# Leaving out the products with a zero matrix ahead of the first convolution of an audio tower

### Which function is being tuned?

```python
def reference(x, ...):
    h = relu(einsum('blfd,fd,fdk->blk', windows(x, 8), filt, W_k) + b_k)   # 248 x 64 per sequence
    h = h + attention(layernorm(h), ...)      # projections, a scan over the tokens, norm, gate, W_o
    h = h + experts(layernorm(h), ...)        # router, top 2 of 8, gelu(xn @ W1[e]) @ W2[e], weighted
    return h
```

### What was edited?

The two calls of `keep_warm` ahead of the first convolution, the function itself and its two constants are taken out. The two waits at the same place stay, and so does everything else.

```diff
-WARM_COLS = 1344
-LATE_WARM_COLS = 512
...
-            def keep_warm(columns):
-
-                for at in range(0, columns, 2 * P):
-                    n = min(2 * P, columns - at)
-                    mm(bank(0, 0)[:, 2 * P:2 * P + n], zeros[:, 0:P], zeros[:, 0:n], start=True, stop=True)
-
...
             pe.wait_ge(zeroed, 1)
-            keep_warm(WARM_COLS)
             pe.wait_ge(first_loaded, 16)
-            keep_warm(LATE_WARM_COLS)
             conv(0, 2, range(0, 3))
             conv(0, 0, range(0, 2))
```

### What does the profiler show before the change?

The page is one execution under the profiler, slowest core; times in us unless marked ns, Lnnn a source line. Parts: engine busy times, 40 slices in busy tenths (PEclk is TensorE's granted clock), DMA queues, the critical chain, the costliest instruction groups (busy, mean ns, idle before and its releaser), DMA issues.

```text
span 157.4 us, 6352 instructions; the slowest of 8 cores (155.9 to 157.4 us)
## 1 busy us (share of the span) xinstructions
PE 144.9 (92%) x2914; PEld 101.1 (64%) x2914; DVE 78.6 (50%) x161; ACT 66.1 (42%) x119; POOL 44.0 (28%) x63
## 2 busy tenths in 40 slices
PE   7999989879999997999987979979999999999991
PEld 5766654534647666978985867734645554677881
DVE  1411369995899665464344433186163813333522
ACT  4012245569515653252353332195847634344000
POOL 6002405251620605000004040007064000779720
PEclk9998888888888888888888885888888888888887
DMA  5996000000000000000000000000000000000003
GB/s 155 251 304 202 4 0 0 4 0 4 0 2 4 6 0 4 4 4 4 4 4 4 4 4 0 4 4 2 4 0 4 0 4 0 6 0 4 4 0 137
DMA packets 1211, 4.52 MB, mean 29 GB/s; under 512 B 144, under 2 KB 160, under 8 KB 1056
## 3 DMA queue, kind: packets, MB, share of 16 engines
q1 hardware_dynamic: 1184, 4.11, 8.6%
HBM read 3.59 MB, written 0.52 MB: 26 GB/s over the span
## 4 chain that ended last, share of the span: by engine, by line
PE 87%; ACT 5%; DVE 4%; issue 2%; POOL 0%; DVEq 0%; POOLq 0%
PE psum L759 12%; PE psum L772 12%; PE psum L407 8%; PE psum L449 8%; PE psum L473 7%; PE psum L611 4%; PE psum L420 4%; PE psum L458 4%; PE psum L627 3%; PE psum L574 3%; PE psum L515 3%; PE psum L785 2%; PE psum L781 2%; PE psum L546 2%; PE psum L696 2%
## 5 line engine op out<-in xcount | busy, mean ns | idle before, releaser
L327 POOL TENSOR_TENSOR st<-st,minus_half 128x8 f32<-128x8 f32 x6 | 10.6, 1759 | 57.1 <-DVE st L1243 57.1
L759 PE MATMUL psum<-staged_hats,w_up 64*64 64x512 f32 x128 | 20.6, 717 | 1.0 <-ACT early L1107 1.0
L363 POOL TENSOR_TENSOR kT<-kT,early 128x512 f32<-128x512 f32 x12 | 15.2, 1276 | 16.9 <-DVE early L1431 16.6
L1107 ACT ACTIVATE early<-psum,rest 128x512 f32<-128x512 f32 x24 | 15.2, 684 | 10.5 <-PE psum L759 10.4
L772 PEld LDWEIGHTS psum<-rest,early 128*64 128x64 f32 x384 | 13.8, 155 | 8.4 <-issue 7.4
L1431 DVE TENSOR_TENSOR early<-psum,conv_sum_gate 128x512 f32<-128x512 f32 x14 | 9.6, 690 | 16.0 <-PE psum L772 14.2
L772 PE MATMUL psum<-rest,early 128*64 128x64 f32 x384 | 15.4, 243 | 0.0
L1345 DVE TENSOR_TENSOR gate_rows<-psum,rest 128x512 f32<-128x512 f32 x10 | 6.9, 691 | 7.6 <-PE psum L611 7.6
L473 PE MATMUL psum<-early,front 128*128 128x496 f32 x16 | 9.7, 716 | 0.2 <-DVE early L1267 0.2
L1082 ACT COPY aT_XT<-psum 128x512 f32<-128x512 f32 x8 | 4.7, 587 | 10.9 <-PE psum L407 10.9
L1267 DVE SCALAR_TENSOR_TENSOR early<-delta_e_neg,first,x1T_rk_og 128x512 f32<-128x512 f32 x12 | 9.1, 786 | 0.1
(11 more groups left out here) (202 smaller groups left out, 302.8 us busy)
## 6 DMA issues: line engine op xcount, KB each, us to landing
front<-in_front SPq DMA_DIRECT2D x1, 1154.0 KB, 9.9
late<-in_x SPq DMA_DIRECT2D x2, 512.0 KB, 5.8
rest<-in_rest SPq DMA_DIRECT2D x1, 536.0 KB, 12.4
w_up<-in_up SPq DMA_DIRECT2D x1, 512.0 KB, 11.4
out<-sq_y SPq DMA_DIRECT2D x2, 256.0 KB, 2.4
first<-in_first SPq DMA_DIRECT2D x1, 268.0 KB, 2.7
b_down<-in_b_down SPq DMA_DIRECT2D x1, 8.0 KB, 12.9
```

The costliest lines, as they stand in the source:

```text
L327: nc.gpsimd.tensor_tensor(Q[q].st[:, 1, :], Q[q].st[:, 0, :], minus_half[:], ALU.pow).then_inc(S[q]["norm_rstd"], 1)
L363: nc.gpsimd.tensor_tensor(t.acc[:], t.acc[:], t.product[:, e % 2, :], ALU.add).then_inc(S[q]["added"], 1)
L759: last = mm(bank(q, k)[dup[b], :], w_up[dup[a], e, b * HALF:(b + 1) * HALF], Q[q].xnT[dup[a], :], start=True, stop=True)
L1107: activation(Q[q].hid[e % HID_SLOTS][a], bank(q, UP_BANKS[n % len(UP_BANKS)]), ACT.Gelu, bias=b_up[:, e:e + 1]).then_inc(S[q]["act_done"], 1)
```

### What were the times without the change?

| what | value |
|---|---|
| time, median of 3 | 159.6 us (159.09 to 160.7) |
| the profiled execution: time, span of its slowest core | 159.16 us, 157.4 us (core 3) |
| spans of the 8 cores | 155.9 to 157.4 us; core 5: 157.0 us |
| busy share of the span | PE (matmul) 92%, DVE (VectorE) 50%, ACT (ScalarE) 42%, POOL (GpSimd) 28% |
| share of the chain that ended last | PE 87%, ACT 5%, DVE 4% |
| granted TensorE clock on core 3, mean | 0.818 of 2.4 GHz |
| the same from 7.1 to 11.3 us, and from 11.3 to 15.0 us | 1.00 and 0.82 |

### What happened to the run time?

New time over old: 0.938, so faster.

Without the zero products the kernel took 150.43 us (median; 148.98 to 158.41) against 159.6 us: a ratio of 0.938, 95% interval 0.933 to 0.944. The forecast was 161.0 us. The profiled execution took 150.49 us, and its slowest core, core 4, spans 148.7 us.

A forecast was written before the change was run, and what follows sets the result against it. TensorE was taken to bound the kernel; 2.35 us lost at 1.2 GHz against up to 1.1 us gained put the slowest core about 1.9 us later, less 0.4 to 0.7 us: about 1.4 us slower, 161.0 us (159.7 to 162.8).

The forecast's parts named there:

- TensorE bounds the kernel: Whole kernel: waits run through convolution matmuls almost without a gap until 20.5 us, so TensorE's start losses or gains reach the end.
- The convolution begins up to 1.1 us earlier, or not at all: First convolution: waiting for input, it moves from 7.19 to about 6.0 us on core 3, not at all on core 5.
- The convolution itself must now run at 1.2 GHz until the clock rises: Start of the convolution: without zero products it runs at 1.2 GHz for about 4.7 us, losing half, 2.35 us.
- The 4.7 us: Start of TensorE's work: time at 1.2 GHz before the clock rises to 2.4 GHz, read from the zero products.
- The cut of the granted clock to 0.82: At 11.3 us, some 4 us into full-rate convolution: if it shifts too, 2 to 4 us at 1.00 return 0.4 to 0.7 us.
- The strongest way to the other side: Kernel start: clock rises within 2 us of real work, loss 1 us, outweighed, 158.8 us; faster by over 1% got 0.07.
- the forecast's 1.4 us: Whole kernel: the forecast's summed slowdown, about 1.9 us on the slowest core less 0.4 to 0.7 us from a later cut.

### Why was the prediction wrong?

- *TensorE bounds the kernel, and what it loses at the start passes to the end.* Right. With the zero products left out the first 68 records of convolution took 2.4 us longer, and the first projection of the attention layer began 1.3 us later (24.94 against 23.60 us).
- *The convolution begins up to 1.1 us earlier, or not at all, since it waits for its input.* Right in its bounds: on the slowest core it began at 6.97 instead of 7.12 us, on the eight cores between 6.20 and 7.25 us. Which core gains was not: the one forecast to gain 1.1 us (core 3) gained 0.34 us, the one forecast to gain nothing (core 5) 0.83 us, both held by the input's transfer.
- *The convolution itself must now run at 1.2 GHz until the clock rises, which costs 2.35 us.* Right in kind, with 208 ns a record in place of 104, and near in size by luck, as two differences nearly cancel: the first 68 records took 10.28 instead of 7.87 us, 2.41 us more. The clock rose only 6.0 us into the convolution of the slowest core (3.0 to 6.0 us on the eight), not 4.7 us, and half of 6.0 us is 3.0 us. Some 0.7 us of that came back in the same records, as before the cut had slowed them from 11.5 us on (an estimate: 0.19 of 3.55 us). The 4.7 us had been read off a row that mixes products of 256 and of 64 columns; the records of the kernel before have the rise 4.0 to 5.8 us behind the first zero product.
- *The cut of the granted clock to 0.82, which came about 4 us into full-rate convolution, shifts by 2 to 4 us and gives back 0.4 to 0.7 us.* This step failed, and with it the sign. The cut was taken as something that comes with full-rate work and can only be put off. It did not come: the granted clock stayed at 1.00 but for a spell at half the clock, and from the first projection to the end the kernel took 123.8 instead of 133.8 us. A term of 0.4 to 0.7 us was 10.0 us.
- *The strongest way to the other side was a clock that rises within 2 us of real work, with 158.8 us.* That was not how it came out: the clock rose 3.0 to 6.0 us behind the start of the convolution. The rival had the right sign for a reason that did not occur.

The main cause of the measured outcome is thus that TensorE's granted clock is no longer cut from 1.00 to 0.81 at 11 to 12 us: mean 0.989 against 0.818 on the slowest core, and 1 of 16 pairs of neighbouring cores cut against 96 of 116 over all executions. The one execution of the changed kernel in which a pair was cut took 158.41 us. Within the kernel before, cut cores span 156.9 us and uncut ones 144.0 us (medians over 29 executions); uncut cores of the changed kernel span 145.8 us. Between uncut cores the change thus costs about 1.9 us, near the forecast's 1.4 us; the whole gain is the cut.

What the zero products had to do with it was narrowed down on the chip. The first 768 of the 1856 columns of zero products, over long before the convolution, brought no cut (149.8 us, 0 of 16 pairs). With the zero products prolonged and the convolution held until all weights had landed, so that it began at 2.4 GHz on all cores at once but 10 us and more behind the rise of the clock, 2 of 16 pairs were cut (157.4 us). A kernel with its convolution at the same time, but with the zero products begun 11 us later, so that the clock rose only 0.3 to 1.8 us ahead of it, had 14 of 24 cut (169.5 us). Those two kernels differ in the number of zero products as well (7232 and 1856 columns), so this comparison by itself does not single out the rise of the clock. Transfers under way are not needed for the cut: with the weight transfers held back until the convolution was under way it came on 6 of 24 pairs (166.9 us), in the profile with no transfer since 9 us. They may still favour it, as the kernel before was cut on 20 of 28 pairs of the same chip. Nor are they enough for it: with the zero products left out and four more transfers added, none of 16 pairs was cut (154.9 us) while the DMA engines were 94% busy under full-rate convolution, though those transfers went to device memory. As far as these runs tell, the zero products thus did harm by their end: they brought the clock to 2.4 GHz right before the heavy work.

The traces bear this out pair by pair. In the profiles of the kernel before, of that with the weight transfers held back and of that with the zero products begun 11 us later, 7 pairs were cut. In each of them at least one core's clock had risen 0.32 to 0.83 us ahead of its convolution. In the 5 uncut pairs of these three, the nearest was 0.89 us. Three more kernels let the clock rise well ahead (2.9 to 13.1 us): that with its convolution behind all loads and two that prolong the zero products and hold some cores back. Their 12 profiled pairs were not cut. That is a pattern in 24 pairs with a narrow margin, not a law. It does not account for the few cuts in kernels whose clock rose long before, nor does it tell why a rise in the midst of the convolution, as in the changed kernel, is harmless; that a jump from light work at 1.2 GHz to heavy work at 2.4 GHz is what counts is an argument that no run measured. Whether the two cores must go over together is open as well. One core whose clock rose 0.5 us ahead of its convolution while its neighbour did no heavy work was not cut, which speaks for it; but it is one pair. The two kernels made to tell (one core of each pair held back, or whole pairs) do not settle it: 0 of 16 and 3 of 24 pairs were cut (151.7 and 156.6 us), but the held cores began only 0.3 to 2.9 us behind the others, not the 5 us meant, and the clock had risen well ahead on all of them.

### What carries over to other kernels?

A clock that is cut for the rest of a kernel is a price to be explained, not a constant: ask what happened in the microseconds ahead of the cut before a forecast keeps it. Work put in to raise TensorE's clock early can cost more than it saves, as here 2.4 us saved in the first convolution records against 10.0 us lost behind them; look at the granted clock to the end of the kernel, on all cores and in several executions. Where the slowest core counts, an event that strikes single pairs of cores is best counted by pair, as the median time hides how often it comes.

### What did the runs show of the hardware?

The cut falls on two neighbouring cores together. In the seven cut pairs that were profiled it came 3.9 to 4.6 us behind the start of the convolution, 0.20 to 0.21 us apart in the two cores' own times. It held to the end, also through stretches in which TensorE was far from full: with the weight transfers held back, TensorE of a cut core was busy for 3.73 of the 6.90 us from 11.5 us on, its clock then fell to half for 6.8 us, and came back to 0.81.

The Trainium skill, "TensorE: Matmul & The Clock Gate", section "Seeing it yourself", tells of a peak-current limit at 13/16 of the clock that takes a whole die down once a third core on it runs dense matmuls, and that zeros as operands don't trip it. The level agrees (0.8125 in the records), and so do the zeros: in the kernel that held its convolution until all weights had landed, zero products kept TensorE of core 6 busy for 9.86 of the 10.70 us ahead of it, at 2.4 GHz and a granted clock of 1.00. The die does not: in the changed kernel's execution of 158.41 us cores 0 and 1 were cut, with a mean of 0.833, while 2 and 3 ran at 0.977 and 0.998, and with the convolution held until all weights had landed none of the eight cores was cut in three of four executions. The measurements decide here.

Another loss is left. In the kernel after, five of eight cores fell to half the clock for a while at 32 to 39 us, behind short waits (in the kernel before two of eight, at 32 to 36 us); core 4 by stretches:

```profile
30.00:34.00 4.00, 2.10 (x66) 1.53 (x67) 3.93 (x10) 2.65 (x5) 1.99 (x1) 0.93 0.01 4
34.00:36.00 2.00, 2.00 (x4) 0.67 (x3) 1.91 (x4) 0.58 (x1) 0.52 (x1) 0.50 0.00 0
```

TensorE was busy for 2.10 of the 4 us ahead of and around the fall. The three cores without it span 143.4 to 144.3 us, the five with it 146.1 to 148.7 us; part of the difference is the later rise of their clock in the convolution.
